# A graph layer's adjacency product: joined transposes, another split of tiles, and high buffers by kind

## What was changed

The pieces keep their tiles in 26 fixed places instead of slots of three, and parts of a piece that lie side by side are turned by one transpose. A block has 15 whole tiles and 63 split ones: 16 P parts and five D parts (pieces 1, 3, 5, 7, 9). P parts have four high buffers of their own, D parts one. ScalarE computes sums and squares of the norm with its accumulating output, in place of VectorE's batch statistics.

```diff
-HIGHS = 5
+P_HIGHS = 4
+D_HIGHS = 1
-KINDS = [
-    [("W", 3), ("P", 3)], [("D", 3), ("W", 1), ("P", 3)], [("P", 3), ("W", 1), ("P", 3)], [("W", 3), ("P", 3)],
-    [("P", 3), ("P", 3)], [("D", 3), ("W", 1), ("P", 3)], [("D", 3), ("W", 1), ("P", 3)], [("W", 3), ("P", 3)],
-    [("P", 3), ("P", 3)], [("D", 3), ("W", 1), ("P", 3)], [("P", 3), ("W", 1), ("P", 3)], [("W", 3), ("P", 3)],
+PIECES_OF = [
+    [[("W", 3)], [("P", 3)]], [[("D", 3)], [("W", 1), ("P", 3)]], [[("P", 3), ("P", 3)]], [[("D", 3)], [("W", 1), ("P", 3)]],
+    [[("P", 3), ("P", 3)]], [[("D", 3)], [("W", 1), ("P", 3)]], [[("W", 3), ("P", 3)]], [[("D", 3)], [("W", 1), ("P", 3)]],
+    [[("P", 3), ("P", 3)]], [[("D", 3)], [("W", 1), ("P", 3)]], [[("P", 3), ("P", 3)]], [[("W", 3)], [("W", 1), ("P", 3)]],
 ]
...
+    LOW_AFTER = {PARTS[p][4] + 2: p for p in ON_DVE if PARTS[p][4] + 2 < NT}
     BY_PE = sorted(range(NP), key=lambda p: (PARTS[p][0], PARTS[p][1] == "D", p))
...
+            def wait_place(eng, n, k, lo, hi):
...
+            old, nb = (k - PER, n) if k >= PER else (k - PER + NPC, n - 1)
+            there = [p for p in BY_PE if PARTS[p][0] == old and PARTS[p][2] < hi and PARTS[p][3] > lo]
+            for kind in ("W", "P", "D"):
+                mine = [p for p in there if PARTS[p][1] == kind]
+                if mine:
+                    wait_used(eng, nb, mine[-1])
...
             # ScalarE, high_parts
-                for s, p in enumerate(SPLIT):
+                for p in SPLIT:
+                    k, kind, lo, hi, step = PARTS[p]
+                    act.wait_ge(turned, n * NT + step + 1)
+                    if step + 1 == STEP_ENDS[k] and p == min(q for q in SPLIT if PARTS[q][4] == step):
                         if k < NPC - RAWS:
                             load_piece(act, k + RAWS, row, rows, (2, 3))
...
-                    wait_high(act, n, s)
-                    nc.scalar.activation(high[s % HIGHS][:, :, 0:g, :], source, ACT.Copy).then_inc(high_done, 1)
+                    if kind == "P":
+                        i = ON_POOL.index(p)
+                        a, b = place(k, lo, hi)
+                        wait(act, p_used, n * NL + i + 1 - P_HIGHS)
+                        nc.scalar.activation(high_p[i % P_HIGHS][:, :, 0:g, :], adjT[:, a:b, 0:g, :], ACT.Copy).then_inc(p_high, 1)
+                    else:
+                        i = ON_DVE.index(p)
+                        wait(act, d_used, n * ND + i + 1 - D_HIGHS)
+                        nc.scalar.activation(high_d[i % D_HIGHS][:, :, 0:g, :], d_turn[:, :, 0:g, :], ACT.Copy).then_inc(d_high, 1)
...
+            def sums(n, rows):
...
+                for t in range(X):
+                    last = nc.scalar.activation(thrown[t][0:m, :], y_ps[0:m, t * P:(t + 1) * P], ACT.Identity, accum_out=total_y[0:m, t:t + 1])
...
+                nc.scalar.activation(minus_mean[0:m, :], total_y[0:m, :], ACT.Copy, scale=-1.0 / P).then_inc(mean_done, 1)
...
+            def squares(n, rows):
...
+                for t in range(X):
+                    last = nc.scalar.activation(thrown[t][0:m, :], y_ps[0:m, t * P:(t + 1) * P], ACT.Square,
+                                                bias=minus_mean[0:m, t:t + 1], accum_out=total_sq[0:m, t:t + 1])
...
-                for t in range(X):
-                    last = nc.vector.bn_stats(stats[0:m, t, :], y_ps[0:m, t * P:(t + 1) * P])
...
-                for t in range(X):
-                    last = nc.vector.bn_aggr(mv[0:m, t, :], stats[0:m, t, :])
```

More of the change, by code:

```diff
@@ L43 @@
 TURN_BACK = 1
-DEVIATION = 5
+LOW_LEFT = 3
+ADD = 4
+SUMS = 5
+SQUARES = 6
+SCALES = 8
 NORMALISE = 9
-STATS_AFTER = 13
-SCALE_AFTER = 21
-LOW_LEFT_AFTER = 5
 def gnn_layer(nc, x, adj, item_feat, w_item, b_item, w_user, b_user, out):
@@ L59, in gnn_layer @@
     PAIRS = NB // 2
-    NPC = len(KINDS)
+    NPC = len(PIECES_OF)
     PER = NPC // SECTIONS
-    PIECES, PARTS = [], []
-    for k, kinds in enumerate(KINDS):
+    PIECES, STEPS, PARTS = [], [], []
+    for k, steps in enumerate(PIECES_OF):
         first = 0 if k % PER == 0 else PIECES[-1][1] + PIECES[-1][2]
[L67 to L70, removed]
@@ L71, in gnn_layer @@
-    NP = len(PARTS)
+        at = 0
+        for parts in steps:
+            STEPS.append((k, at, at + sum(m for _, m in parts)))
+            for kind, m in parts:
+                PARTS.append((k, kind, at, at + m, len(STEPS) - 1))
+                at += m
+        PIECES.append((k // PER, first, at))
+    NP, NT = len(PARTS), len(STEPS)
     ENDS = [sum(1 for p in PARTS if p[0] <= k) for k in range(NPC)]
+    STEP_ENDS = [sum(1 for t in STEPS if t[0] <= k) for k in range(NPC)]
     AHEAD = [Q if k % RAWS == 0 else 0 for k in range(NPC)]
-    BIG = [p for p in range(NP) if PARTS[p][3] - PARTS[p][2] > 1 or ONES == 0]
@@ L77, in gnn_layer @@
[L77 to L80, removed]
     SPLIT = [p for p in range(NP) if PARTS[p][1] != "W"]
     WHOLE = [p for p in range(NP) if PARTS[p][1] == "W"]
-    NS, NW = len(SPLIT), len(WHOLE)
+    ON_POOL = [p for p in range(NP) if PARTS[p][1] == "P"]
@@ L84, in gnn_layer @@
+    ON_DVE = [p for p in range(NP) if PARTS[p][1] == "D"]
+    NS, NW, NL, ND = len(SPLIT), len(WHOLE), len(ON_POOL), len(ON_DVE)
     WIDE = [PARTS[p][3] - PARTS[p][2] for p in WHOLE]
     AT_W = [sum(WIDE[:i]) for i in range(NW + 1)]
-    ON_POOL = [s for s in range(NS) if PARTS[SPLIT[s]][1] == "P"]
-    ON_DVE = [s for s in range(NS) if PARTS[SPLIT[s]][1] == "D"]
-    LOW_AFTER = {SPLIT[s] + LAG: s for s in ON_DVE}
+    LOW_AFTER = {PARTS[p][4] + 2: p for p in ON_DVE if PARTS[p][4] + 2 < NT}
@@ L95, in gnn_layer @@
     assert 0 < LEFT <= Q and NB % 2 == 0 and TAIL % X == 0
-    assert NPC % RAWS == 0 and len(BIG) % SLOTS == 0 and NS % HIGHS == 0 and (ONES == 0 or len(ONE) % ONES == 0)
-    assert all(AHEAD[k] + nb * Q <= PIECE * Q for k, (_, _, nb) in enumerate(PIECES)) and all(kinds[-1][0] == "P" for kinds in KINDS)
-    assert sum(nb for _, _, nb in PIECES) == SECTIONS * WIDTH and max(LOW_AFTER) < NP
+    assert NPC % RAWS == 0 and PER == RAWS and NL % P_HIGHS == 0 and ND % D_HIGHS == 0
+    assert all(PIECES[k][1:] == PIECES[k % PER][1:] for k in range(NPC)) and sum(nb for _, _, nb in PIECES) == SECTIONS * WIDTH
@@ L100, in gnn_layer @@
+    assert all(steps[-1][-1][0] == "P" and all(len(parts) == 1 for parts in steps if parts[0][0] == "D") for steps in PIECES_OF)
     ctx = ExitStack()
@@ L112, in gnn_layer @@
         base = -(-nc.sbuf_base // 32) * 32
[L113 to L118, removed]
+        sb("slots", [P, WIDTH, G, Q])
+        adjT = nc.alloc_sbuf_tensor_at("adjT", [P, WIDTH, G, Q], FP32, offset=base)
+        lows = nc.alloc_sbuf_tensor_at("lows", [P, WIDTH, G, Q], FP32R, offset=base)
+        raw = [sb(f"raw{s}", [P, G, AHEAD[s] + PIECES[s][2] * Q]) for s in range(RAWS)]
+        high_p = [sb(f"high_p{s}", [P, PART, G, Q], FP32R) for s in range(P_HIGHS)]
+        high_d = [sb(f"high_d{s}", [P, PART, G, Q], FP32R) for s in range(D_HIGHS)]
         h_high = sb("h_high", [P, NS, PART, P], FP32R)
@@ L146, in gnn_layer @@
         y_t = y_ps[:, :].rearrange("p (t f) -> p t f", t=X)
-        mv = small_ps[:, 0:2 * X].rearrange("p (t m) -> p t m", t=X)
+        thrown = [small_ps[:, t * P:(t + 1) * P] for t in range(X)]
         left_turn = xT_ps[2 * Q:3 * Q, :].rearrange("p (g i) -> p g i", g=G)
@@ L250, in place, with wait_low @@
[L250 to L259, removed]
+        def wait_low(eng, n, p):
+            if p in ON_DVE:
+                wait(eng, low_by_dve, n * ND + ON_DVE.index(p) + 1)
+            else:
+                wait(eng, low_by_pool, n * NL + ON_POOL.index(p) + 1)
@@ new lines, in wait_used, with place @@
+        def wait_used(eng, n, p):
+            kind = PARTS[p][1]
+            if kind == "W":
+                eng.wait_ge(whole_used, n * NW + WHOLE.index(p) + 1)
+            elif kind == "P":
+                eng.wait_ge(p_used, n * NL + ON_POOL.index(p) + 1)
+            else:
+                eng.wait_ge(d_used, n * ND + ON_DVE.index(p) + 1)
+        def place(k, lo, hi):
+            return PIECES[k][1] + lo, PIECES[k][1] + hi
+        def wait_place(eng, n, k, lo, hi):
+            if is_first(n) and k < PER:
+                a, b = place(k, lo, hi)
+                over = [s for s in range(SECTIONS) if FEAT_AT[s] < b * TILE and FEAT_AT[s + 1] > a * TILE]
@@ L318, in low_parts @@
                 g = rows // Q
-                for s in ON_POOL:
-                    lo, hi = place(SPLIT[s])
-                    pool.wait_ge(high_done, n * NS + s + 1)
+                for i, p in enumerate(ON_POOL):
+                    lo, hi = place(PARTS[p][0], PARTS[p][2], PARTS[p][3])
+                    pool.wait_ge(p_high, n * NL + i + 1)
                     nc.gpsimd.tensor_tensor(lows[:, lo:hi, 0:g, :], adjT[:, lo:hi, 0:g, :],
-                                            high[s % HIGHS][:, :, 0:g, :].bitcast(FP32), ALU.subtract).then_inc(low_by_pool, 1)
```

(112 more changed lines are left out.)

72 lines of the change are left out of this document (30 added, 42 removed).

## The program it belongs to

```python
h = item_feat @ W_item.T + b_item          # 10000 x 128
b = x @ W_user.T + b_user
y = x + relu(adj @ h + b)                  # adj is 10000 x 10000, float32
out = (y - mean(y)) / sqrt(var(y) + 1e-5)  # over the 128 features of a row
```

## Where the time went without the edit

| | |
|---|---|
| median of 3 runs | 1216.97 us (1216.55 to 1217.88) |
| profiled execution | 1216.14 us, span 1214.2 us |
| TensorE matmul busy | 1189.9 us (98%) |
| VectorE busy | 1080.0 us (89%) |
| GpSimd busy | 1108.2 us (91%) |
| ScalarE busy | 672.8 us (55%) |
| granted TensorE clock | 0.996 |
| chain that ended last | PE 52%, POOL 26%, issue 13% |

### Profiler output for the unedited kernel

One profiled execution on the slowest core, in us unless ns is written; L12 is line 12 of the kernel. 1 busy time (PEld: TensorE's weight loads), 2 busy tenths in 40 slices (PEclk: granted clock), 3 DMA queues, 4 the chain that ended last, 5 costly groups with the idle time before them and its releaser, 6 DMA issues.

```text
span 1214.2 us, 17415 instructions
## 1 busy us (share of the span) xinstructions
PE 1189.9 (98%) x4779; PEld 857.7 (71%) x4779; DVE 1080.0 (89%) x994; ACT 672.8 (55%) x635; POOL 1108.2 (91%) x348
## 2 busy tenths in 40 slices
PE   8899999999999999999999999999999999999996
PEld 7566767676767676767777776767676777776786
DVE  3889989898989898989899898989898989898974
ACT  5554655555555555555555656565555556565643
POOL 4789999999999999999999989898989999999995
PEclk9999999999999999999999999999999999999999
DMA  8999999999999999999999999999999999999983
GB/s 210 346 360 354 361 354 364 351 361 358 356 358 354 356 362 356 354 353 368 350 357 352 366 352 358 348 370 342 369 345 361 350 363 352 359 354 355 351 233 102
DMA packets 513206, 416.61 MB, mean 343 GB/s; under 512 B 16992, under 2 KB 508176, under 8 KB 513180
## 3 DMA queue, kind: packets, MB, share of 16 engines
q1 hardware_dynamic: 261636, 210.92, 54.3%
q10 hardware_dynamic: 251544, 205.37, 51.7%
HBM read 411.10 MB, written 5.12 MB: 343 GB/s over the span
## 4 chain that ended last, share of the span: by engine, by line
PE 52%; POOL 26%; issue 13%; DVE 3%; SPq 2%; ACT 1%; ACTq 1%; DMA 1%; POOLq 0%; DVEq 0%
PE acc L388 50%; POOL lows L322 26%; DVE adjT L587 2%; SPq L271 2%; ACTq L279 1%; DMA raw<-in_adj_dram 1%; ACT high L532 1%; PE acc L424 1%; PE y_ps L380 0%; PE xT_ps L371 0%; SPq L279 0%; PE acc L425 0%; DVE lows L593 0%; ACT xy L497 0%; DVE stats L617 0%
## 5 line engine op out<-in xcount | busy, mean ns | idle before, releaser
L322 POOL TENSOR_TENSOR lows<-adjT,high 128x1536 fp32r<-128x1536 f32 (+1 forms) x320 | 1086.9, 3435 | 72.8 <-ACT high L532 72.7
L587 DVE STREAM_TRANSPOSE adjT<-raw 128x1536 f32<-128x1536 f32 (+3 forms) x520 | 737.8, 1465 | 1.0 <-DMA raw<-in_adj_dram 0.3
L532 ACT ACTIVATE high<-adjT 128x1536 fp32r<-128x1536 f32 (+1 forms) x320 | 462.9, 1459 | 469.4 <-issue 187.6
L388 PE MATMUL acc<-high,h_high 128*128 128x512 f32 (+1 forms) x1200 | 544.3, 455 | 1.6 <-ACT high L532 1.6
L388 PE MATMUL acc<-high,h_low 128*128 128x512 f32 (+1 forms) x1200 | 463.5, 387 | 0.0
L388 PE MATMUL acc<-lows,h_high 128*128 128x512 f32 (+1 forms) x1200 | 336.9, 389 | 6.2 <-POOL lows L322 5.8
L388 PE MATMUL acc<-adjT,h_full 128*128 128x512 f32 (+1 forms) x720 | 335.6, 584 | 0.0
L388 PEld LDWEIGHTS acc<-high,h_high 128*128 128x128 f32 x1200 | 226.0, 188 | 88.1 <-issue 43.7
L388 PEld LDWEIGHTS acc<-high,h_low 128*128 128x128 f32 x1200 | 226.2, 189 | 84.5 <-issue 45.5
L388 PEld LDWEIGHTS acc<-lows,h_high 128*128 128x128 f32 x1200 | 221.3, 188 | 61.6 <-POOL lows L322 16.5
L388 PEld LDWEIGHTS acc<-adjT,h_full 128*128 128x128 f32 x720 | 134.3, 190 | 91.1 <-issue 76.3
(11 more groups left out here) (51 smaller groups left out, 245.1 us busy)
## 6 DMA issues: line engine op xcount, KB each, us to landing
raw<-in_adj_dram ACTq DMA_DIRECT2D x228, 448.0 KB, 9.1
raw<-in_adj_dram SPq DMA_DIRECT2D x228, 448.0 KB, 8.8
raw<-in_adj_dram ACTq DMA_DIRECT2D x228, 384.0 KB, 9.3
raw<-in_adj_dram SPq DMA_DIRECT2D x209, 384.0 KB, 9.3
raw<-in_adj_dram SPq DMA_DIRECT2D x19, 416.0 KB, 8.3
xy<-in_x_dram SPq DMA_DIRECT2D x19, 256.0 KB, 8.0
out_dram<-xy ACTq DMA_DIRECT2D x19, 256.0 KB, 8.5
raw<-in_adj_dram SPq DMA_DIRECT2D x12, 252.0 KB, 5.0
```

The source lines that it names most:

```text
L322: nc.gpsimd.tensor_tensor(lows[:, lo:hi, 0:g, :], adjT[:, lo:hi, 0:g, :], high[s % HIGHS][:, :, 0:g, :].bitcast(FP32), ALU.subtract).then_ ...
L388: return nc.tensor.matmul(total, weights, moving[:, 0:g, :].rearrange("p g i -> p (g i)"), start=first, stop=final)
L532: nc.scalar.activation(high[s % HIGHS][:, :, 0:g, :], source, ACT.Copy).then_inc(high_done, 1)
L587: nc.vector.transpose(dst, raw[k % RAWS][:, 0:g, at + lo * Q:at + hi * Q].rearrange("p g (b i) -> p b g i", i=Q)).then_inc(turned, 1)
```

## Measured

The changed kernel took 1,564 to 1,659 us in six runs (median 1,609.5 us; before 1,216.95 us). The profiled execution took 1,564.27 us with a span of 1,562.4 us.

The account below looks back on a forecast made before the run. The prediction took TensorE to bound the kernel: 4 to 4.5 us lost and 0.5 saved, some 3.5 us in each of 19 blocks, add 66 us. It forecast 1283 us, range 1230 to 1315.

Parts of the forecast that it names:

- VectorE loses some fixed cost and the statistics, ScalarE gains about 4 us, and both have room: In each block: moving the norm's statistics from VectorE adds about 4 us to ScalarE; neither engine was expected to limit the time.
- The hold-up at the single high buffer of VectorE's parts, 4 to 4.5 us a block: Between D parts, TensorE stalls about 1.2 us at three hops and 0.7 us at the fourth: 4 to 4.5 us lost.
- TensorE saves 0.5 us a block by the three more split tiles: On TensorE's path: a split tile costs 0.69 us, a whole one 0.86; three more split save 0.5 of about 58.8 us.

## Review

### Why the prediction was wrong

The main cause: moving the norm's sums and squares to ScalarE. Undone by itself, it takes the changed kernel from 1,565 us to 1,304 us; added by itself to the kernel before, it takes that from 1,217 to 1,300 us. What it costs thus depends on the rest of the change. The prediction was slower, 1,283 us, between 1,230 and 1,315; the side was right, the size and the main reason were not.

- *"VectorE loses some fixed cost and the statistics, ScalarE gains about 4 us, and both have room"*: the norm's move was given no cost. This step failed. In the kernel before with only the norm moved, the work on ScalarE found room: up to 800 us ScalarE and SyncE issue their loads within 0.4 us of each other at all pieces but the two behind each branch back in the loop, whether or not the norm's work lies ahead. Its instructions did not. Each accumulating operation is two instructions (0.26 and 0.18 us), and ScalarE's loop body grew from 302 to 340 records. The kernels with the norm on ScalarE (bodies of 340 to 364 records) fetch 47 or 48 blocks of instructions on queue 14, all the others (300 to 308 records) 12 or 13, and at every branch back in the loop ScalarE then stands still for 5.4 to 7.6 us in place of 0.2. In the changed kernel these halts are 47 us by themselves, of the 261 us that the norm's move costs there. Code length was not changed by itself in a run; that it is the fetch, and not the work, rests on where in the trace ScalarE falls behind. And VectorE saved little: its product for the norm's bias rose from 0.16 to 1.2 us in the mean in the changed kernel, which takes back most of the 1.3 us of statistics that it dropped. In the kernel before with only the norm moved it took 2.9 us in most blocks, and blocks without a branch lasted 60.2 to 60.7 us in place of some 58.9; whether the product is the reason was not tried.
 The Trainium skill's page "Runtime: NRT & Kernel Launch", section "Instruction fetch mechanics", says that a taken branch whose target is outside the instructions held forces a fetch before the engine goes on. The trace agrees: 7.4 us at the branch with a fetch, 0.2 us without one.

- *The rate of the loads was not in the sum at all.* The kernel before drew 356 GB/s in the loop, and one of its stretches of some 2 us shows 371: 4% more. That rate goes with both halves of the partitions being written at the same time, SyncE issuing one and ScalarE the other. In the changed kernel ScalarE comes late and is then held up to 6 us in an issue, and the halves take turns at 212 and 217 GB/s. With SyncE made to wait for ScalarE, and the norm still there, the kernel took 1,382 to 1,468 us, so 170 to 180 us of the loss hang on the loads' timing. With the quarters dealt out so that both queues write the same half, the kernel before took 1,761 us at 237 GB/s. There the columns that are read go along with the partitions that are written, and the run does not tell the two apart. But coming late is not enough for the fall, as with the norm back on VectorE ScalarE is 2 to 6 us late at seven pieces in twelve and the rate holds at 325 to 331 GB/s; and issuing together does not prevent it, as with SyncE waiting the rate still fell to 240 GB/s in one stretch.
 The Trainium skill's page "SBUF — State Buffer", section "Door 1: The DMA port swizzle", says that partitions 0 to 63 reach only half of the 16 ports through which transfers reach SBUF, the memory of the buffers, and 64 to 127 the other half. The runs agree: 212 to 237 GB/s for one half at a time, 371 for both.

- *The hold-up at the single high buffer of VectorE's parts, 4 to 4.5 us a block.* The wait exists, but this term was given too much. In the changed kernel with the norm back, TensorE waits 78.2 us in all for GpSimd's low parts (before 5.8), 3.9 us a block, about as forecast; but with five shared buffers on top it still waits 53.6 us, and with separate transposes as well 44.8. Sharing the buffers thus gives back about 25 us (1.2 us a block), separate transposes about 9. The sharing frees three of the four waits between D parts of a block; the forecast gave these three 1.2, 1.2 and 0.7 us, 3.1 us a block, so they measured less than half. The fourth, from piece 7 to piece 9, was never undone by itself. Total times point the same way, though their ranges overlap: 1,299 to 1,312 us, then 1,277 to 1,307, then 1,255 to 1,284. In the kernel before, whose D parts stand in neighbouring pieces, the same buffer cost 138 us (one run), and with the norm on ScalarE sharing the buffers gave nothing back (1,560 to 1,655 us). That the forecast of 1,283 us lies near the 1,304 us of the kernel without the norm's move is luck: the wait has about the forecast size, and the buffer is only part of its cause.

- *TensorE saves 0.5 us a block by the three more split tiles.* TensorE did not set the end in any kernel with the change, so this can't be seen.

What stays open: what tips the loads into taking turns, and why two queues that both have loads waiting go on so; and what of the last 38 to 67 us, with buffers, norm and transposes all undone, is the fifth D part with its list of parts, what the one wait at the D buffer that stays, and what the fixed places.

### What to carry to other kernels

Before moving small operations to an engine that is half idle, count its instructions in the loop and look at the queue that fetches them: here a body of 340 records and more cost a halt at each branch back, one of 308 did not, and as that engine also issued loads, what followed was more than the halts. Where two engines load the two halves of the partitions, let both wait for the same event with nothing long ahead of it (it helped here, and did not suffice), and read the load rate of each queue in stretches of 2 us: the busy share is 1.1 whether it moves 371 or 212 GB/s. When several parts of a change hurt, undoing one can show nothing; add them one by one to the kernel before as well.

### What the runs showed of the hardware that was not expected

- Loads to partitions 0 to 63 alone or 64 to 127 alone ran at 212 to 217 GB/s, both halves together at 371, with the same queues and loads; two queues that wrote the same half together had 232.
- An issue of a load held ScalarE for up to 6 us when loads were backed up (two issues took 0.94 us in the kernel before).
- A kernel can fall from one rate into another in mid-run: with buffers shared, transposes apart and the norm on ScalarE, 331 GB/s up to 760 us, 231 from 880 us on, with the same loop.
- VectorE's product of two 128x4 operands in SBUF took 2.9 us in most blocks of the kernel before with only the norm moved, and in the changed kernel 0.16 us in some blocks and up to 3.1 in others; as one instruction with an operand in PSUM it took 0.16 us in every block of the kernel before.
